# Bottleneck convolutions in front of attention and experts: third convolution in plain float32, its statistics taken from PSUM, shorter coefficient chains

**Profiler page.** The page is one execution under the profiler, slowest core; times in us unless marked ns, Lnnn a source line. Parts: engine busy times, 40 slices in busy tenths (PEclk is TensorE's granted clock), DMA queues, the critical chain, the costliest instruction groups (busy, mean ns, idle before and its releaser), DMA issues.

```text
span 712.7 us, 13755 instructions
## 1 busy us (share of the span) xinstructions
PE 609.1 (85%) x3884; PEld 539.5 (76%) x3884; DVE 461.6 (65%) x1500; ACT 317.5 (45%) x625; POOL 211.2 (30%) x193
## 2 busy tenths in 40 slices
PE   6653579888889996439999999999999999999991
PEld 3542468777778885428999999999999899999881
DVE  1688699898998786535565565565565655655640
ACT  1644577777766552103343344334334333433430
POOL 5230112212647456641221212221221221222211
PEclk9887599999999997559999999999999999999996
DMA  9481778877786982241246382734725528422211
GB/s 274 142 315 40 293 282 310 305 261 292 263 322 249 345 335 81 85 136 31 47 149 202 54 296 47 252 98 91 260 46 164 186 46 274 84 39 42 33 19 15
DMA packets 50517, 121.23 MB, mean 170 GB/s; under 512 B 7564, under 2 KB 39184, under 8 KB 44304
## 3 DMA queue, kind: packets, MB, share of 16 engines
q1 hardware_dynamic: 30704, 98.62, 38.2%
q0 software_dynamic: 11136, 14.00, 11.5%
q10 hardware_dynamic: 8608, 7.73, 4.0%
HBM read 68.22 MB, written 52.11 MB: 169 GB/s over the span
## 4 chain that ended last, share of the span: by engine, by line
PE 64%; DVE 21%; issue 5%; ACT 5%; POOL 2%; DMA 1%; DVEq 0%; ACTq 0%; SPq 0%; POOLq 0%
PE ps L844 44%; PE ps L871 6%; DVE wset L1108 4%; DVE stt L1019 2%; PE ps L671 2%; PE ps L738 2%; PE ps L837 2%; PE ps L775 2%; POOL rows_by_expert L441 2%; PE ps L727 2%; PE ps L681 1%; DVE tc L1010 1%; ACT xh L536 1%; DVE img L1102 1%; DVE bst L989 1%
## 5 line engine op out<-in xcount | busy, mean ns | idle before, releaser
L463 POOL DMA_INDIRECT out<-ys,xr x56 | 86.7, 1548 | 302.4 <-DVE ys L1378 228.5
L844 PE MATMUL ps<-wset,hTh 128*128 x896 | 161.5, 281 | 3.3 <-DVE hTl L1346 3.3
L844 PEld LDWEIGHTS ps<-wset,hTh 128*128 128x128 f32 x896 | 140.3, 188 | 10.1 <-issue 5.5
L844 PE MATMUL ps<-wset,xrTh 128*128 x448 | 147.1, 410 | 0.0
L637 ACT ACTIVATE hb<-hb 128x512 f32<-128x512 f32 x112 | 70.3, 633 | 134.6 <-DVE hb L1367 134.6
L844 PE MATMUL ps<-wset,hTl 128*128 x448 | 125.5, 280 | 0.0
L643 ACT CAST hTh<-ps 128x512 fp32r<-128x512 f32 x112 | 60.2, 590 | 98.5 <-PE ps L871 98.0
L1373 DVE TENSOR_TENSOR yb<-ps,bset 128x256 f32<-128x256 f32 x56 | 23.8, 424 | 122.5 <-PE ps L844 122.5
L844 PEld LDWEIGHTS ps<-wset,xrTh 128*128 128x128 f32 x448 | 81.2, 191 | 15.8
L844 PE MATMUL ps<-wset,xrTl 128*128 x224 | 89.4, 399 | 0.0
L1367 DVE TENSOR_TENSOR hb<-ps,bset 128x512 f32<-128x512 f32 x112 | 75.4, 684 | 18.8 <-PE ps L844 18.8
(11 more groups left out here) (189 smaller groups left out, 950.6 us busy)
## 6 DMA issues: line engine op xcount, KB each, us to landing
split_weights<-wset SPq DMA_DIRECT2D x16, 2048.0 KB, 7.4
wset<-split_weights SPq DMA_DIRECT2D x32, 1024.0 KB
wset<-in_ew SPq DMA_DIRECT2D x16, 1024.0 KB, 10.3
xr<-rows_by_expert ACTq DMA_DIRECT2D x56, 132.5 KB, 2.2
bset<-in_eb SPq DMA_DIRECT2D x8, 640.0 KB
img<-in_x SPq DMA_DIRECT2D x8, 392.0 KB, 6.3
out<-img SPq DMA_DIRECT2D x16, 196.0 KB
rows_by_expert<-padrow SPq DMA_DIRECT2D x9, 132.5 KB, 2.7
```

The lines of the kernel that those rows point to most:

```text
L463: pool.indirect_dma_start(out, bass.IndirectOffsetOnAxis(xr[:, r % XR, C + E:ROW].bitcast(U32), 0), ys[:, r % YS, :], None, compute_op=ALU ...
L844: last = pe.matmul(dst, rows_k[:, k * 128:(k + 1) * 128], wset[:, bass.ds(column(k) + rest, width)], start=(k == 0 and n == 0), stop=(k == ...
```

**Old kernel.**

- median of three runs: 713.44 us (712.32 to 713.58)
- the profiled execution's own time: 714.49 us
- its span in the profile: 712.7 us
- busy in the span: PE 609.1 (85%), DVE 461.6 (65%), ACT 317.5 (45%), POOL 211.2 (30%)

**Task.**

```python
# x: [16, 256, 14, 14]
def _bn(x, gamma, beta):
    mean = jnp.mean(x, axis=(0, 2, 3), keepdims=True)
    var = jnp.var(x, axis=(0, 2, 3), keepdims=True)
    xn = (x - mean) * jax.lax.rsqrt(var + EPS)
    return gamma.reshape(1, -1, 1, 1) * xn + beta.reshape(1, -1, 1, 1)
out = jax.nn.relu(_bn(_conv(x, w1, b1, 1, 0), g1, be1))      # 1x1, 256 -> 64
out = jax.nn.relu(_bn(_conv(out, w2, b2, 1, 1), g2, be2))    # 3x3, 64 -> 64
out = _bn(_conv(out, w3, b3, 1, 0), g3, be3)                 # 1x1, 64 -> 256
out = jax.nn.softplus(residual_scale)[0] * out
return jax.nn.relu(x + out)
# then: t = tokens(x); t = t + attention(ln(t)); t = t + experts(ln(t))
```

**Patch.** x's first quarter is loaded in two parts, and the first convolution's weights once, with VectorE doubling them. The small vectors are loaded from ScalarE's queue. The third convolution is one plain float32 product per output, on 64 partitions. Its statistics are read from PSUM, and ScalarE's copy of an output to `img` now waits for them. The coefficients come by another polynomial with fewer steps (two iterations), some operations are issued without waiting for the one before, and the final multiplication by softplus is folded into gamma and beta earlier. The softplus operations sit in the first chain of coefficients. The split of the experts' first two matrices comes later: on ScalarE behind the second convolution's copies, on GpSimd behind the second coefficients.

```diff
@@ -50,6 +50,7 @@
 UNITS = 2 * E
 UW = 2 * FF
 EARLY = 2
+X_PARTS = ((0, 2), (2, 4), (4, 8), (8, 12), (12, 16))
@@ -166,15 +167,13 @@
             pad = mem("pad", [128, B * 256], FR)
-            mid2 = mem("mid2", [128, TOKENS], FR)
+            mid2 = mem("mid2", [MID, TOKENS])
             relu = mem("relu", [128, 2, CW])
             w1s = mem("w1s", [128, 2, 128])
             w2s = mem("w2s", [128, 9, MID])
             w2c = mem("w2c", [128, 9, 2, MID], FR)
             cr = mem("cr", [128, 2, CW])
-            w3s = mem("w3s", [128, C])
-            w3h = mem("w3h", [128, C], FR)
-            w3l = mem("w3l", [128, C], FR)
+            w3s = mem("w3s", [MID, C])
         with ExitStack() as scope:
             def mem(name, shape):
                 return scope.enter_context(nc.sbuf_tensor(name, shape, F32))
@@ -202,13 +201,15 @@
         psT, psX, psQ, psK, psV = (ps[:, n, :] for n in range(5))
         psE, psC, psL = ps[:, 5, :], ps[:, 6, :], ps[:, 7, :]
-        s_x = [sem(f"x_loaded{q}") for q in range(4)]
+        s_x = [sem(f"x_loaded{q}") for q in range(len(X_PARTS))]
         s_w1 = sem("conv1_weights_loaded")
+        s_w1d = sem("conv1_weights_doubled")
         s_wc = sem("conv_weights_loaded")
         s_wa = sem("attention_weights_loaded")
         s_const = sem("constants_built")
         s_conv = sem("conv_products")
         s_cst = sem("conv_stats")
+        s_st3 = sem("conv3_stats")
         s_fin = sem("conv_coefficients")
         s_ca = sem("conv_applied")
         s_wh = sem("conv_weights_leading")
@@ -264,17 +265,15 @@
         @block.sync
         def _(sp):
-            for q in range(4):
+            for q, (lo, hi) in enumerate(X_PARTS):
                 for k in range(2):
-                    sp.dma_start(img[:, 4 * q:4 * q + 4, k * HW:(k + 1) * HW],
-                                 x[4 * q:4 * q + 4, k * 128:(k + 1) * 128, :].rearrange("b p n -> p b n")
+                    sp.dma_start(img[:, lo:hi, k * HW:(k + 1) * HW],
+                                 x[lo:hi, k * 128:(k + 1) * 128, :].rearrange("b p n -> p b n")
                                  ).then_inc(s_x[q], 16)
-            sp.dma_start(vecs[:, :, :, :], norms).then_inc(s_wc, 16)
             for h in range(2):
                 part = slice(h * MID, (h + 1) * MID)
                 sp.dma_start(w2s[part, :, :], w2t.rearrange("y x i o -> i (y x) o")).then_inc(s_wc, 16)
-                sp.dma_start(w3s[part, :], w3t).then_inc(s_wc, 16)
-            sp.dma_start(rs[:, 0:1], res_scale.rearrange("(a b) -> a b", a=1).to_broadcast([128, 1])).then_inc(s_wc, 16)
+            sp.dma_start(w3s[:, :], w3t).then_inc(s_wc, 16)
             def rest_made(u):
                 if u < EARLY:
@@ -402,11 +401,10 @@
                 pool.wait_ge(s_hi, u + 1)
                 pool.tensor_tensor(part_lo[a], raw[a], part_hi[a].bitcast(F32), ALU.subtract).then_inc(s_lo, 1)
-            pool.wait_ge(s_wh, 2)
+            pool.wait_ge(s_wh, 1)
             pool.tensor_tensor(w2c[:, :, 1, :], w2s[:, :, :], w2c[:, :, 0, :].bitcast(F32),
                                ALU.subtract).then_inc(s_wl, 1)
-            pool.tensor_tensor(w3l[:, :], w3s[:, :], w3h[:, :].bitcast(F32), ALU.subtract).then_inc(s_wl, 1)
-            pool.wait_ge(s_pl, CHUNKS)
+            pool.wait_ge(s_fin, 4)
             for u in range(EARLY):
                 split_rest(u)
@@ -479,42 +477,40 @@
                 act.copy(part_hi[a], raw[a]).then_inc(s_hi, 1)
-            for m in range(2):
-                act.dma_start(w1s[:, :, m * MID:(m + 1) * MID],
-                              w1t.rearrange("(k p) m -> p k m", p=128)).then_inc(s_w1, 16)
+            act.dma_start(w1s[:, :, 0:MID], w1t.rearrange("(k p) m -> p k m", p=128)).then_inc(s_w1, 16)
+            act.dma_start(vecs[:, :, :, :], norms).then_inc(s_wc, 16)
+            act.dma_start(rs[:, 0:1], res_scale.rearrange("(a b) -> a b", a=1).to_broadcast([128, 1])).then_inc(s_wc, 16)
             act.wait_ge(s_wc, 16 * NCW)
             act.copy(w2c[:, :, 0, :], w2s[:, :, :]).then_inc(s_wh, 1)
-            act.copy(w3h[:, :], w3s[:, :]).then_inc(s_wh, 1)
-            for u in range(2):
-                split_leading(u)
-
-            def apply(layer, c):
-
-                if layer or c >= 2:
-                    act.wait_ge(s_pl, CHUNKS * layer + c - 1)
-                n = (128, MID)[layer]
-                act.activation(relu[0:n, c % 2, :], ps_chunk(c, n), ACT.Relu, bias=coef[0:n, layer, 1, 0:1],
-                               scale=coef[0:n, layer, 0, 0:1]).then_inc(s_ca, 1)
-
-            act.wait_ge(s_fin, 1)
-            for c in range(CHUNKS):
-                apply(0, c)
-
             act.wait_ge(s_sp, 1)
             act.activation(rs[:, 2:3], rs[:, 1:2], ACT.Exp, scale=-1.0).then_inc(s_sp, 1)
             act.wait_ge(s_sp, 3)
             act.activation(rs[:, 4:5], rs[:, 3:4], ACT.Ln).then_inc(s_sp, 1)
+
+            def apply(layer, c, out):
+
+                n = (128, MID)[layer]
+                act.activation(out, ps_chunk(c, n), ACT.Relu, bias=coef[0:n, layer, 1, 0:1],
+                               scale=coef[0:n, layer, 0, 0:1]).then_inc(s_ca, 1)
+
+            act.wait_ge(s_fin, 2)
+            for c in range(CHUNKS):
+                if c >= 2:
+                    act.wait_ge(s_pl, c - 1)
+                apply(0, c, relu[:, c % 2, :])
             for c in range(CHUNKS):
                 act.wait_ge(s_conv, CHUNKS + c + 1)
                 if c >= 2:
                     act.wait_ge(s_cs, c - 1)
                 act.copy(cr[0:MID, c % 2, :], ps[MID:128, c, 0:CW]).then_inc(s_cr, 1)
-            act.wait_ge(s_fin, 2)
+            for u in range(2):
+                split_leading(u)
+            act.wait_ge(s_fin, 4)
             for c in range(CHUNKS):
-                apply(1, c)
+                apply(1, c, mid2[:, c * CW:(c + 1) * CW])
             for c in range(CHUNKS):
                 for h in range(2):
-                    act.wait_ge(s_conv, 2 * CHUNKS + 2 * c + h + 1)
+                    act.wait_ge(s_st3, 2 * c + h + 1)
                     act.copy(img[:, 2 * c:2 * c + 2, (2 + h) * HW:(3 + h) * HW],
                              ps_chunk((2 * c + h) % 8).rearrange("p (b n) -> p b n", b=2)).then_inc(s_ca, 1)
@@ -662,18 +658,19 @@
         @block.tensor
         def _(pe):
-            pe.wait_ge(s_w1, 32)
+            pe.wait_ge(s_w1d, 1)
             for c in range(CHUNKS):
-                if c % 2 == 0:
-                    pe.wait_ge(s_x[c // 2], 32)
+                for q, (lo, hi) in enumerate(X_PARTS):
+                    if lo == 2 * c:
+                        pe.wait_ge(s_x[q], 32)
                 for k in range(2):
                     last = pe.matmul(ps_chunk(c), w1s[:, k, :], img[:, 2 * c:2 * c + 2, k * HW:(k + 1) * HW],
                                      start=(k == 0), stop=(k == 1))
                 last.then_inc(s_conv, 1)
             pv = pad[:, :].rearrange("p (b r c) -> p b r c", b=B, c=16)
-            pe.wait_ge(s_wl, 2)
+            pe.wait_ge(s_wl, 1)
             for c in range(CHUNKS):
                 pe.wait_ge(s_pl, c + 1)
                 for t in range(9):
@@ -687,11 +684,8 @@
                 for h in range(2):
                     n = 2 * c + h
                     pe.wait_ge(s_ca, CHUNKS + n + 1 if n < 8 else 2 * CHUNKS + n - 7)
-                    pe.wait_ge(s_pl, CHUNKS + c + 1)
-                    for k, w in enumerate((w3h, w3l)):
-                        last = pe.matmul(ps_chunk(n % 8), w[:, h * 128:(h + 1) * 128], mid2[:, c * CW:(c + 1) * CW],
-                                         start=(k == 0), stop=(k == 1))
-                    last.then_inc(s_conv, 1)
+                    pe.matmul(ps_chunk(n % 8), w3s[:, h * 128:(h + 1) * 128], mid2[:, c * CW:(c + 1) * CW],
+                              start=True, stop=True).then_inc(s_conv, 1)
             pe.wait_ge(s_wa, 9 * 16)
             pe.wait_ge(s_const, NCONST)
             pe.wait_ge(s_ca, 4 * CHUNKS)
@@ -923,37 +917,52 @@
                 ins.then_inc(s_cst, 1)
                 done[0] += 1
-            def coefficients(m, parts, halves, mult=None):
+            def coefficients(m, parts, halves, gamma, beta, between=()):
                 P, H = slice(0, parts), slice(0, halves)
                 dve.wait_ge(s_cst, done[0])
+                between = list(between)
                 for h in range(halves):
-                    chain(V.bn_aggr(bmv[P, h, :], bst[P, h, :, :].rearrange("p c s -> p (c s)")))
+                    stat(V.bn_aggr(bmv[P, h, :], bst[P, h, :, :].rearrange("p c s -> p (c s)")))
                 mean, var = bmv[P, H, 0], bmv[P, H, 1]
-                v, y, t, d = (bn[P, n, H] for n in range(4))
-                chain(V.tensor_scalar(v, var, BN_EPS, None, ALU.add))
-
-                chain(V.tensor_scalar(y.bitcast(I32), v.bitcast(I32), 1, -1, ALU.logical_shift_right, ALU.bitwise_xor))
+                v, y, t, d, w = (bn[P, n, H] for n in range(5))
```

(79 more changed lines are left out.)

**Effect.** The kernel now needs 0.54% more time.

The changed kernel takes 716.13 us (median of 10 runs, 715.46 to 720.88) against 712.94 us before (10 runs, 711.58 to 714.65). The ratio is 1.0054 with a 95% interval of [1.0035, 1.0074]: slower by 3.2 us, where 5.0 us less was forecast. (The ratio is estimated from all runs; the medians alone give 1.0045, and the means differ by 3.9 us.) The profiled execution has a span of 714.4 us against 712.7, a difference of 1.7 us only: the profiled execution of the kernel before (714.49 us) was among the longer ones of its kernel.

A forecast was written before the change was run, and what follows sets the result against it. The prediction took a chain of barriers up to the attention stage as the bound, with TensorE pacing the third convolution. Gains of 0.8 + 0.8 + 0.4 + 3.0 = 5.0 us gave 708.4 us, range 706.3 to 710.6.

The forecast's parts named there:

- The third convolution takes 12.2 to 13.2 us, its first two chunks or less slow: Third convolution on TensorE: eight plain float32 chunks, 2.62 us each at half clock and 1.37 later, 12.2 to 13.2 us.
- 17.1 to 18.1 us instead of 20.6: First apply to first mix: convolution 12.2 to 13.2, apply 0.7, last statistics 0.7, coefficients 3.5 us; 3.0 us less.
- The first convolution starts 0.8 us earlier: First barrier, TensorE's start at 6.15 us: half the bytes of x and one weight load instead of two, 0.8 us earlier.
- 0.4 us less for each of the first two coefficient chains: First two coefficient chains: a few operations fewer, 0.4 us less in each; the second took 3.42 us before.
- The third, estimated at 3.5 us: Coefficients after the third convolution's last statistics, before the first mix: 3.5 us.
- 0.4 us from softplus standing elsewhere: Second convolution: softplus and its table load no longer stand ahead of ScalarE's copies, which ended behind TensorE; 0.4 us less.
- In sum 2.0 us ahead of the third apply: Gains before the third convolution's first apply at 47.34: 0.8 first start, 0.8 two coefficient chains, 0.4 softplus.
- the forecast 62.9 us: Start of the attention stage, 67.92 us before the change, with the whole forecast gain of 5.0 us passed to it.
- What is gained in the convolutions passes whole to the end: The gain passes whole to the attention stage, as nothing later has a date of its own; 5.0 us in all.
- The strongest way to a slower kernel: Third convolution: lower clock throughout, eight chunks at 2.62 us, 21 us, total 716.5 us; slower by over 0.2% had chance 0.02.

**Why the prediction was wrong.**

**The main cause.** The third convolution was moved from 128 partitions (leading part and rest of its input, one above the other) to 64. TensorE then stayed at its lower clock, 0.50 of full speed, for all of its 21.3 us, though it was busy without a gap, and the kernel became 3.2 us slower (716.13 us against 712.94) instead of faster. With the same products on 128 partitions, the added 64 rows of the weights being zero and those of the data one, and all else equal (GpSimd's work moved out of the way in both) the clock rose to 1.00 and the convolution took 13.65 us; the kernel took 709.79 us instead of 716.55. With fp32r products on 64 partitions the clock stayed at 0.50 again, for 10.8 gapless us, so the number format is not what holds it down (one run). Why the chip grants the lower clock to such products is not shown; that it goes with the 64 partitions is.

Point by point:

- **The third convolution takes 12.2 to 13.2 us, its first two chunks or less slow: wrong, and this is the step that failed.** The prediction read it off the first convolution, which has the same passes over 392 columns in plain float32 and did speed up after two chunks, but which runs on 128 partitions. The third took 21.3 us, 8 to 9 more. On 128 partitions the term comes out at 13.65 us, with a slow start of 5.8 us. The upper bound was also added up a little low: two chunks at 2.62 us and six at 1.37 are 13.5 us, not 13.2.
- **From the third convolution's first apply (ScalarE's scale, offset and relu of its input) to the first mix (where the attention stage starts) 17.1 to 18.1 us instead of 20.6: it was 26.1** (45.05 to 71.16). With 128 partitions and VectorE free it was 18.6 us.
- **The first convolution starts 0.8 us earlier: too small by half.** The start came 1.6 us earlier (4.55 against 6.15); waits for the next parts of x took back some of it, and 1.2 us were left at the last statistics.
- **0.4 us less for each of the first two coefficient chains: right, 0.5 each.** The second took 2.94 us (42.11 to 45.05) against 3.42; the first, from the start of the last statistics to the first apply, 3.71 against 4.24. The third, estimated at 3.5 us, took 3.46 (67.70 to 71.16).
- **0.4 us from softplus standing elsewhere: it came, and most of it was hidden.** From the second convolution's last output to the second chain it took 1.8 us after (40.3 to 42.11) and 2.2 before (41.7 to 43.92). But the 72 passes themselves took 16.16 us instead of 15.88, as the clock rose 3.6 us after their start instead of 2.9. So from the first apply to the second chain only 0.1 us is left (19.87 against 19.97). No run moves softplus alone, so its share is not shown.
- **In sum 2.0 us ahead of the third apply: 2.3 measured** (45.05 against 47.34). Without the failed step the first mix would have been near the forecast 62.9 us: it was at 63.5 in the run with 128 partitions and VectorE free.
- **What is gained in the convolutions passes whole to the end: right in sign, in size only roughly.** The first mix moved by +3.2 us and the median by +3.2; in the run just named by 4.4 us less, and the median by 3.7 less against the runs beside it (709.79 against 713.51). With 128 partitions alone it was 0.5 us earlier in the one execution profiled, and the median 3.2 less. Behind the first mix the profiled executions differ by up to 2.9 us. No run puts GpSimd's split, now 12 us later, back where it was, so what that alone costs is not shown.
- **The strongest way to a slower kernel was named with what then happened and its time:** the lower clock throughout, 21 us, 716.5 us in all. It was held unlikely (0.02 for a slower kernel) for the reason that TensorE would be fed without gaps and had sped up in the first convolution. It was fed without gaps, and that did not suffice; the 64 partitions were not thought of. The three rising stretches in the trace of the kernel before were all on 128 partitions, so they were no evidence for 64.
- **Missed altogether:** VectorE's two operations on gamma and beta were blocked for 4.5 us each by GpSimd's split, which the change puts beside them. On 64 partitions this costs nothing: freed of it, the kernel took 716.55 us. With 128 partitions TensorE stopped after eight outputs for 1.9 us and then ran slowly again, and the first mix came at 67.5 instead of 63.5 us (1.1 of these 4 us are a later start in that execution). In the medians the two kernels, 710.36 and 709.79 us, are not told apart.

**What to carry to other kernels.**

Before a product is moved to fewer partitions, look in the traces for a stretch on as few partitions at the full clock; a rate taken from a 128-partition stretch may be twice too good, and zero rows that fill up the contraction can be worth their memset (6.8 us in the whole kernel here). Halving the operand by dropping a split does not only exchange passes: it can change the clock under all of them. When work of GpSimd is moved, check which small VectorE operations it will now run beside: 4.5 us for each of two operations here, on the path only where TensorE was fast enough to wait for them.

**What the hardware showed.**

- On 64 partitions the granted clock stayed at 0.50 for 21.3 us of gapless plain float32 passes and for 10.8 us of fp32r passes. On 128 partitions, after a like idle time, it stood at 1.00 about 6 us after the start at 45.8 us, and zeros in the added weight rows did not prevent that. In the second convolutions, all on 128 partitions, it rose between 2.9 us (kernel before) and 5.8 us (kernel with 128 partitions alone) after their start.
- A VectorE operation on 128x2 elements took 4.51 us while GpSimd split a 128x2048 tile beside it, and 0.23 us without it. The Trainium skill, "SBUF — State Buffer", section "SBUF: two separate sides", calls the port pair that the two engines share an exclusive lock, held for a whole instruction; the trace agrees, as each of the two blocked operations is as long as one split (8.97 us for two). VectorE's statistics read from PSUM ran at 0.57 us beside the same split, in the kernel on 64 partitions with the split moved behind the first statistics.
- In the kernel with 128 partitions alone, a stop of TensorE of 1.9 us, with the clock at 1.00, was followed by a fall to 0.50 in the passes behind it (at about 57.4 us, 1.3 us after they began again). That the stop caused it is not shown.
